# A 16-times-16-block matrix power kernel: one level of seven block products against 26 products of 4x4 by 4x2 blocks

## The chip, the cores and the metric

The kernel runs on one core of a Trainium2 chip. The metric is the device time of one execution in microseconds (us), smaller is better; the kernel before takes 1036.36 us as the median of 3 runs (1036.18 to 1036.38). TensorE is called PE in the rows, VectorE DVE, ScalarE ACT, GpSimd POOL, and SyncE SP.

## What is computed

The reference normalises each row of x (8 batches, 2048 nodes, 128 channels), takes its positive part h, and adds to x a graph convolution of order 3 with one adjacency matrix A (2048x2048) used twice:

```
h = relu(layernorm(x))
y = h W0 + (A h)(W1+W4) + (A A h)(W2+W5) + (A A A h)(W3+W6)
x + y
```

Both kernels compute it in Horner's order: U0 = h V3, then three hops U(k+1) = A U(k) + h V(2-k), and x is added at the last. U is 2048 nodes by 1024 columns (8 batches of 128 channels), held as 128x512 tiles (one block of 128 nodes, four batches), 32 of them, which the program calls units. Everything is float32; each factor is split into a high and a low part of a type that TensorE reads in one pass, and a product of two tiles is three matmuls: high times low, high times high, low times high.

## The kernel before

**Start.** For each of 32 units a 128x512 tile of x is loaded, normalised (DVE statistics, POOL subtraction of the mean, L436), transposed on TensorE (L495), split in two (L585, L721) and multiplied by four weight matrices (L512 to L514). ScalarE and VectorE take the results out of PSUM: two terms go to DRAM ("y_spill") by way of buffers that are the later tiles of A (`y_out`, slots 0 to 3 of `a_raw`), the others stay in SBUF.

**Hops.** A is seen as 2x2 quadrants of 8x8 blocks. Seven products a hop (`PRODUCTS`) replace the eight of the plain way. Each product takes a sum or difference of one or two quadrants of A (left side) and of U (right side) and adds its result to one or two quadrants of the next U. A product has 8 steps of 24 matmuls; a step uses one 128x1024 tile of A. Three hops are 168 steps and 4032 matmuls.

The work of a step t on each engine, in program order:
- SP loads the tiles of A three steps ahead (`load_a(t + 3)`, L363) into one of six slots of `a_raw`. In the first hop a left side of two quadrants takes two loads and a sum; the sum is written to DRAM (`a_sums`) by `keep_sum` and read back in the later hops.
- POOL adds the two tiles of A (`sum_left`, L445), and the two tiles of U for the next product's right side (`sum_right`, L460); in the last hop it also adds x (L468).
- ACT makes the high part of the next tile of A (`left_hi(t + 1)`, L626) and of a right side (`right_hi`, L645).
- DVE adds the last results from PSUM to U (`gather`, L752), makes the low part of A (`left_lo`, L727) and of right sides (`right_lo`, L732).
- PE runs `step(t)`, which waits for `a_ready` (the low part of A), for `r_ready` (right sides) and for its PSUM bank to be gathered.

Each engine works through its own queue in order, and waits on semaphores. A slot of `a_raw` comes free by what its content was: the second term of a sum after the addition, the tile of which high and low parts are made after `left_lo` and, where it is a sum, after its store to DRAM.

Of the kernel before, what the change touches and what calls it, by code (L numbers as in the profile page):

```python
# [34 lines left out]
STEPS = TOTAL * QB  # L35

EARLY = {12 + 2 * k: k for k in range(QB)}
QUADS = [(1, 0), (0, 0), (1, 1), (0, 1)]
FIRST = {q: min(r for r, p in enumerate(PRODUCTS) if q in p[4]) for q in QUADS}
FINAL = {q: max(r for r, p in enumerate(PRODUCTS) if q in p[4]) for q in QUADS}  # L40
LAST_READ = {q: max(r for r, p in enumerate(PRODUCTS) if q in p[2]) for q in QUADS}
# [10 lines left out]
def homes():

    at = [{(0, 0): 0, (0, 1): 1, (1, 0): 2, (1, 1): 3}]
    free = [4, 5, 6]
    for _ in range(HOPS):
        now = at[-1]
        at.append({(1, 0): free[0], (0, 0): free[1], (1, 1): free[2], (0, 1): now[1, 0]})
        free = [now[1, 1], now[0, 0], now[0, 1]]
    return at  # L60


HOME = homes()


def terms(t):

    return PRODUCTS[t // QB % NP]
# [10 lines left out]

def raw_slots():  # L80
# [17 lines left out]


def l_sums_before(t):  # L100
    return sum(loads(i) == 2 for i in range(t))


def kept_before(t, slot):

    return sum(loads(i) == 2 and RAW_SLOT[raw_before(i)] == slot for i in range(t))


PAIRED = [r for r, p in enumerate(PRODUCTS) if len(p[0]) == 2]


def r_sums_before(k):
    return sum(len(PRODUCTS[i // QB % NP][2]) == 2 for i in range(k))


def r_sum_slot(j):

    return 0 if j < QB else j % 2


def r_sum_older(j):

    if j <= QB:
        return j - 1
    return j - 2 if j > QB + 1 else -1


def prepared_at(t):

    n, s = divmod(t, QB)  # L130
    out = []
    if 2 <= s <= 5:
        out = [QB * (n + 1) + s - 2]
    elif s == 7:
        out = [QB * (n + 1) + 4, QB * (n + 1) + 5]
    elif s == 0 and n:
        out = [QB * n + 6, QB * n + 7]
    return [k for k in out if k < QB * TOTAL]


def x_added_at(t):

    n, s = divmod(t, QB)
    base = NP * (HOPS - 1)
    plan = {
        base - 2: (0, (0, 0, 0, 2, 2, 2, 1, 1)),
        base - 1: (8, (0, 0, 2, 1, 1, 2, 1, 1)),
        base: (16, (1, 1, 1, 1, 1, 1, 1, 1)),
        base + 3: (24, (0, 0, 2, 1, 1, 2, 1, 1)),
    }  # L150
    if n not in plan:
        return []
# [660 lines left out]
```

## Time and profile before

| | |
|---|---|
| median of 3 runs | 1036.36 us |
| the profiled execution | 1038.29 us, span 1036.3 us |
| TensorE busy | 1026.9 us, 99% of the span |
| VectorE busy | 653.6 us, 63% |
| ScalarE busy | 363.3 us, 35% |
| GpSimd busy | 368.7 us, 36% |
| moved by DMA | 194.21 MB |

The span runs from the first to the last instruction of the profiled execution. Busy time of TensorE counts overlapping matmuls once, so that a stretch in which it is always busy has as many microseconds busy as it is long. The start takes the first 118 us; the three hops follow, 305 us each.

### The profile page before, as it was taken

Reading aid. Unit: us, or ns where it says so; the run is one execution under the profiler, and the core shown is the slowest. Engines: PE = TensorE matmul, PEld = TensorE weight load, DVE = VectorE, ACT = ScalarE, POOL = GpSimd, SP = SyncE. Lnnn points to the kernel's source line nnn. Section 1 sums busy time; section 2 is a strip of 40 time slices with the busy share of each in tenths; the row PEclk is TensorE's granted clock in tenths of the full one; section 3 lists DMA queues with packets and bytes.
Section 4 is the critical chain, followed back from the end, with each engine's and each line's share of the span. In section 5 each row is a group of like instructions: output and inputs, shape, how many; then the busy total and the mean of one; then the engine's idle time right before and its main releaser. Section 6 shows DMA issues by size and latency. Waiting matters only on the chain.

```text
span 1036.3 us, 12599 instructions
## 1 busy us (share of the span) xinstructions
PE 1026.9 (99%) x4584; PEld 847.6 (82%) x4584; DVE 653.6 (63%) x1002; ACT 363.3 (35%) x603; POOL 368.7 (36%) x231
## 2 busy tenths in 40 slices
PE   9999999999999999999999999999999999999998
PEld 7877888878888888888888888888888888888887
DVE  6888567998778667556555455664665555555542
ACT  6999623323232332223322332233222322323221
POOL 3354116797466357201312013445611223312110
PEclk9999999999999999999999999999999999999999
DMA  5768736878997558722234222647523436434331
GB/s 181 248 229 302 264 135 232 296 284 286 345 308 258 212 174 315 273 94 90 101 102 180 86 100 79 241 168 295 192 102 119 146 102 221 135 122 153 142 112 71
DMA packets 62188, 194.21 MB, mean 187 GB/s; under 512 B 6448, under 2 KB 6448, under 8 KB 59824
## 3 DMA queue, kind: packets, MB, share of 16 engines
q1 hardware_dynamic: 51760, 164.06, 45.5%
q10 hardware_dynamic: 10368, 29.36, 7.4%
q8 instruction: 36, 0.59, 0.2%
q14 instruction: 24, 0.20, 0.1%
HBM read 145.16 MB, written 48.23 MB: 187 GB/s over the span
## 4 chain that ended last, share of the span: by engine, by line
PE 89%; ACT 3%; POOL 2%; issue 2%; DMA 2%; DVE 2%; SPq 0%; POOLq 0%; ACTq 0%; DVEq 0%
PE ps_proj L538 14%; PE ps_proj L540 14%; PE ps_proj L539 14%; PE ps_turn L538 13%; PE ps_turn L539 13%; PE ps_turn L540 13%; PE ps_proj L512 2%; PE ps_proj L514 2%; PE ps_proj L513 2%; DMA a_raw<-panels 1%; ACT a_raw L606 1%; POOL r_sum L460 1%; PE ps_turn L495 1%; PE ps_proj L568 1%; DVE a_lo L727 1%
## 5 line engine op out<-in xcount | busy, mean ns | idle before, releaser
L626 ACT ACTIVATE a_hi<-a_raw 128x1024 fp32r<-128x1024 f32 x168 | 178.4, 1062 | 637.9 <-PE ps_proj L540 310.1
L727 DVE TENSOR_TENSOR a_lo<-a_raw,a_hi 128x1024 fp32r<-128x1024 f32 x168 | 241.8, 1439 | 224.2 <-ACT a_hi L626 224.2
L460 POOL TENSOR_TENSOR r_sum<-u_blocks 128x512 f32<-128x512 f32 x120 | 180.6, 1514 | 425.7 <-DVE r_ring L732 425.7
L538 PE MATMUL ps_turn<-r_ring,a_hi 128*128 128x512 f32 x672 | 261.4, 389 | 0.0
L539 PE MATMUL ps_turn<-r_ring,a_hi 128*128 128x512 f32 x672 | 261.4, 389 | 0.0
L540 PE MATMUL ps_turn<-r_ring,a_lo 128*128 128x512 f32 x672 | 261.4, 389 | 0.0
L538 PE MATMUL ps_proj<-r_ring,a_hi 128*128 128x512 f32 x656 | 255.4, 389 | 0.7 <-DVE a_lo L727 0.7
L540 PE MATMUL ps_proj<-r_ring,a_lo 128*128 128x512 f32 x656 | 255.2, 389 | 0.0
L539 PE MATMUL ps_proj<-r_ring,a_hi 128*128 128x512 f32 x656 | 255.2, 389 | 0.0
L540 PEld LDWEIGHTS ps_turn<-r_ring,a_lo 128*128 128x128 f32 x672 | 126.2, 188 | 26.2
L538 PEld LDWEIGHTS ps_turn<-r_ring,a_hi 128*128 128x128 f32 x672 | 126.2, 188 | 26.2
L539 PEld LDWEIGHTS ps_turn<-r_ring,a_hi 128*128 128x128 f32 x672 | 126.2, 188 | 26.1
L538 PEld LDWEIGHTS ps_proj<-r_ring,a_hi 128*128 128x128 f32 x656 | 123.2, 188 | 27.0 <-issue 1.5
L540 PEld LDWEIGHTS ps_proj<-r_ring,a_lo 128*128 128x128 f32 x656 | 123.2, 188 | 25.6
L539 PEld LDWEIGHTS ps_proj<-r_ring,a_hi 128*128 128x128 f32 x656 | 123.2, 188 | 25.5
L445 POOL TENSOR_TENSOR a_raw<-a_raw 128x1024 f32<-128x1024 f32 x40 | 106.2, 2657 | 94.7 <-DMA a_raw<-panels 94.7
L752 DVE TENSOR_TENSOR u_blocks<-u_blocks,ps_turn 128x512 f32<-128x512 f32 x144 | 93.2, 681 | 73.6 <-PE ps_turn L540 73.6
L752 DVE TENSOR_TENSOR u_blocks<-u_blocks,ps_proj 128x512 f32<-128x512 f32 x144 | 93.1, 681 | 58.5 <-PE ps_proj L540 51.2
L732 DVE TENSOR_TENSOR r_ring<-r_sum,r_ring 128x512 fp32r<-128x512 f32 x120 | 113.1, 960 | 0.4 <-ACT r_ring L645 0.4
L645 ACT ACTIVATE r_ring<-r_sum 128x512 fp32r<-128x512 f32 x120 | 71.7, 617 | 5.4 <-POOL r_sum L460 5.4
L468 POOL TENSOR_TENSOR u_blocks<-u_blocks,a_raw 128x512 f32<-128x512 f32 x32 | 45.6, 1435 | 37.8 <-DMA a_raw<-x_units 37.8
L512 PE MATMUL ps_proj<-r_ring 128*128 128x512 f32 x128 | 53.1, 415 | 1.5 <-DVE r_ring L721 1.0
(52 smaller groups left out, 590.4 us busy)
## 6 DMA issues: line engine op xcount, KB each, us to landing
a_raw<-panels SPq DMA_DIRECT2D x128, 512.0 KB, 5.0
a_raw<-a_sums SPq DMA_DIRECT2D x80, 512.0 KB, 3.2
a_sums<-a_raw ACTq DMA_DIRECT2D x40, 512.0 KB, 5.0
u_blocks<-y_spill SPq DMA_DIRECT2D x18, 1024.0 KB, 7.2
y_spill<-a_raw SPq DMA_DIRECT2D x32, 512.0 KB, 3.0
a_raw<-x_units SPq DMA_DIRECT2D x48, 256.0 KB, 3.7
out<-u_blocks ACTq DMA_DIRECT2D x32, 256.0 KB, 2.0
x_more<-x_units SPq DMA_DIRECT2D x8, 256.0 KB, 3.7
```

The costliest lines, as they stand in the source:

```text
L445: nc.gpsimd.tensor_tensor(first, first, second, ALU.add if sign > 0 else ALU.subtract).then_inc(a_summed, 1)
L460: nc.gpsimd.tensor_tensor(r_sum[:, r_sum_slot(j), :], home(n // NP, used[0], blk), home(n // NP, used[1], blk), ALU.add if sign > 0 else A ...
L468: nc.gpsimd.tensor_tensor(gathered, gathered, x_res[:, k % 2, :], ALU.add).then_inc(x_added, 1)
L512: nc.tensor.matmul(bank, hi, v_lo, start=True, stop=False)
L538: nc.tensor.matmul(bank[:], hi, u_lo, start=jb == 0, stop=False)
L539: nc.tensor.matmul(bank[:], hi, u_hi, start=False, stop=False)
L540: last = nc.tensor.matmul(bank[:], lo, u_hi, start=False, stop=jb == QB - 1)
L626: nc.scalar.activation(a_hi[:, t % 2, :], a_raw[:, raw_slot(t, 0), :], ACT.Copy).then_inc(a_hi_ready, 1)
L645: nc.scalar.activation(r_ring[:, k % RING, 0, :], right_side(k), ACT.Copy).then_inc(r_hi_ready, 1)
L727: nc.vector.tensor_tensor(a_lo[:, t % 2, :], a_raw[:, raw_slot(t, 0), :], a_hi[:, t % 2, :].bitcast(F32), ALU.subtract).then_inc(a_ready, 1)
L732: nc.vector.tensor_tensor(r_ring[:, k % RING, 1, :], right_side(k), r_ring[:, k % RING, 0, :].bitcast(F32), ALU.subtract).then_inc(r_ready, 1)
L752: last = nc.vector.tensor_tensor(to, to, ps_hop[e % 4][:], ALU.add if into[q] > 0 else ALU.subtract)
```

## The change

The algorithm of a hop changes: A is seen as 4x4 blocks of 512x512 and U as 4x2 blocks of 512x512, and 26 products replace the 32 of the plain way. A product is now 2 steps of 24 matmuls, with four right-side tiles: 26 x 48 = 1248 matmuls a hop where there were 1344, 3744 in all where there were 4032.

- **Left sides** are sums of one to six blocks (64 blocks in 26 products). In the first hop POOL adds the first terms (`add_left`, three steps ahead) and DVE the fourth term, or the fifth and sixth (`add_left_late`, two steps ahead, at the end of its work of a step). The sums are kept in DRAM for the later hops as before.
- **Slots.** `a_raw` has five slots where it had six. `raw_slots` gives each term the slot that its rule takes to be free first. `load_a` runs four steps ahead.
- **Right sides** are made row by row in `r_sum`; some change the sum of the product before in place by one term instead of adding anew. Before the high part is taken, ACT copies a right side to PSUM as well (`ps_right`), and `right_lo` on DVE reads it there. `left_lo` still reads its tiles from SBUF.
- **Results.** Where the next product goes to almost the same blocks of U, a PSUM bank is not cleared but carried on (`carried`), and only the blocks that differ are gathered (`targets`): 37 block updates of four tiles a hop.
- U has two full homes, so the spilled terms are loaded eight blocks a hop, and all units of the start are stored alike (`next_apart` is gone). Tiles of x come in through `x_more` and three rows of `r_sum`.

```diff
-QB = NB // 2
+QB = NB // 4
 PRODUCTS = [
-    (((1, 1),), 0, ((1, 0), (0, 0)), -1, {(0, 0): 1, (1, 0): 1}),
...
+    ((43,), (31, 41), (31, 41)),
+    ((43, -34), (32, 41), (42, -31)),
+    ((23, 34, -31, -33), (32,), (-31, -32)),
+    ((13, 32, 43, -33), (31, -32), (-31,)),
+    ((23,), (21, 31), (21, 22, 31, 32)),
...
+    ((14, 22, -21, -24, -32, -41), (22,), (22,)),
 ]
+SP = 2
+STEPS = TOTAL * SP
-RAW = 6
+RAW = 5
-RING = 12
+RING = 8
+def late_adds(t):
+
+    return min(max(loads(t) - 3, 0), 2)
+
+
+def early_adds(t):
+    return loads(t) - 1 - late_adds(t)
 def raw_slots():
     slots, held, last = [], [], {}
+    free = [1, 2, 3, 4, 0]
     for t in range(STEPS):
         for i in range(loads(t)):
-            k = len(slots)
-            first = raw_before(NP * QB)
-            slot = (k + 4) % RAW if k < first else (k - first) % (RAW - 1)
+            among = range(RAW if t < NP * SP else RAW - 1)
+            slot = min((v for v in among if last.get(v) != (t, 0)), key=lambda v: free[v])
             held.append(last.get(slot))
             slots.append(slot)
-            last[slot] = (t, i, k)
+            last[slot] = (t, i)
+            free[slot] = 10 + t - 2 + 0.25 * i if i else 10 + t + (1 if loads(t) > 1 else 0)
     return slots, held
...
+                user, i = RAW_HELD[k]
+                if i > early_adds(user):
+                    sp.wait_ge(a_added_late, late_before(user) + i - early_adds(user))
+                elif i:
+                    sp.wait_ge(a_added, early_before(user) + i)
+                else:
+                    sp.wait_ge(a_ready, user + 1)
+                    if loads(user) > 1:
+                        sp.wait_ge(sum_kept[slot], 16 * kept_before(user + 1, slot))
...
+            def add_left(t):
+                into = a_raw[:, raw_slot(t, 0), :]
+                for i in range(1, early_adds(t) + 1):
+                    if i == 1:
+                        wait_raw(pool, t, 0)
+                    else:
+                        pool.wait_ge(a_added, early_before(t) + i - 1)
+                    wait_raw(pool, t, i)
+                    nc.gpsimd.tensor_tensor(into, into, a_raw[:, raw_slot(t, i), :],
+                                            ALU.add if lefts(t)[i] > 0 else ALU.subtract).then_inc(a_added, 1)
...
             def right_hi(k):
...
+                if right_by_psum(k):
...
+                    nc.scalar.activation(ps_right[k % 2][:], right_side(k), ACT.Copy)
                 if k >= RING:
-                    m, b = divmod(k - RING, QB)
-                    wait_step(act, QB * m + (6 if b < 4 else 7))
+                    wait_step(act, SP * (n - 2) + 1)
                 nc.scalar.activation(r_ring[:, k % RING, 0, :], right_side(k), ACT.Copy).then_inc(r_hi_ready, 1)
...
+            def add_left_late(t):
+                into = a_raw[:, raw_slot(t, 0), :]
+                for i in range(early_adds(t) + 1, loads(t)):
...
+                    wait_raw(dve, t, i)
+                    nc.vector.tensor_tensor(into, into, a_raw[:, raw_slot(t, i), :],
+                                            ALU.add if lefts(t)[i] > 0 else ALU.subtract).then_inc(a_added_late, 1)
...
             for t in range(STEPS):
-                if t >= 2:
-                    gather(t - 2)
+                if t:
+                    gather(2 * t - 1)
                 if t + 1 < STEPS:
                     left_lo(t + 1)
+                gather(2 * t)
                 for k in prepared_at(t):
                     right_lo(k)
+                if t + 2 < STEPS:
+                    add_left_late(t + 2)
```

`raw_slots` gives these slots to the terms of the first steps of four-term products (products 2 and 3, steps 4 to 7): 2, 0, 4, 0; then 4, 0, 1, 0; then 1, 0, 3, 0; then 3, 0, 2, 0. The second and the fourth term of each of the four tiles take slot 0. Products 8 (steps 16 and 17) and 15 (steps 30 and 31) likewise send two terms of a tile through one slot; product 25 (steps 50 and 51) sends five terms of a tile through two. The four-term products 12, 19 and 21 have a slot for each term. Products 7, 9, 14 and 16 have three terms.

Where the instructions stand now is shown at three places. First POOL at the beginning of the first hop, before: the tile additions `a_raw<-a_raw` (L445) each take two fresh tiles from two slots (the semaphores `a_landed` are numbered by slot), all six slots in turn, and right-side additions (L460) stand between them.

```order
L436 TENSOR_TENSOR r_sum<-r_sum,mean_var 128x512 [waits stats_ready]
L445 TENSOR_TENSOR a_raw<-a_raw 128x1024 [waits a_landed1,a_landed0]
L445 TENSOR_TENSOR a_raw<-a_raw 128x1024 [waits a_landed3,a_landed2]
L445 TENSOR_TENSOR a_raw<-a_raw 128x1024 [waits a_landed5,a_landed4]
L445 TENSOR_TENSOR a_raw<-a_raw 128x1024 [waits a_landed1,a_landed0]
L460 TENSOR_TENSOR r_sum<-u_blocks 128x512 [waits placed,kept,r_ready]
L445 TENSOR_TENSOR a_raw<-a_raw 128x1024 [waits a_landed3,a_landed2]
```

The same place now; the additions to a tile of A are L495, those of right sides L519.

```order
L495 TENSOR_TENSOR a_raw<-a_raw 128x1024 [waits a_landed2,a_landed1]
L519 TENSOR_TENSOR r_sum<-u_blocks 128x512 [waits placed,kept,r_ready,turned] x4
L495 TENSOR_TENSOR a_raw<-a_raw 128x1024 [waits a_landed4,a_landed3]
L495 TENSOR_TENSOR a_raw<-a_raw 128x1024 [waits a_landed0,a_landed2]
L495 TENSOR_TENSOR a_raw<-a_raw 128x1024 [waits a_landed4,a_added]
L495 TENSOR_TENSOR a_raw<-a_raw 128x1024 [waits a_landed0,a_landed4]
L495 TENSOR_TENSOR a_raw<-a_raw 128x1024 [waits a_landed1,a_added]
L519 TENSOR_TENSOR r_sum<-u_blocks 128x512 [waits kept,placed,r_hi_ready] x2
L495 TENSOR_TENSOR a_raw<-a_raw 128x1024 [waits a_landed0,a_landed1]
```

The first addition is that of step 2, behind it stand all four right-side rows of product 1, then the addition of step 3, and from the fourth row on steps 4, 5 and 6, each with one addition from slot 0.

Second, SP's loads of steps 4 to 6 in the kernel now (the loads L427 of tiles of A).

```order
L427 DMA a_raw<-panels 128x1024 [waits a_ready]
L427 DMA a_raw<-panels 128x1024 [waits a_added] x3
L427 DMA a_raw<-panels 128x1024 [waits a_added_late]
L427 DMA a_raw<-panels 128x1024 [waits sum_kept1,a_ready]
L427 DMA a_raw<-panels 128x1024 [waits a_added] x2
L427 DMA a_raw<-panels 128x1024 [waits a_added_late]
L427 DMA a_raw<-panels 128x1024 [waits sum_kept3,a_ready]
```

The three rows `a_added` after the first are the third and fourth term of step 4 and the first of step 5. Most loads now wait for an addition (`a_added` on POOL, `a_added_late` on DVE). At the matching place before, loads wait in pairs for the low part and store of a tile and for one addition.

```order
L363 DMA a_raw<-panels 128x1024 [waits sum_kept2,a_ready]
L363 DMA a_raw<-panels 128x1024 [waits a_summed]
L363 DMA a_raw<-panels 128x1024 [waits sum_kept4,a_ready]
L363 DMA a_raw<-panels 128x1024 [waits a_summed]
L363 DMA a_raw<-panels 128x1024 [waits sum_kept0,a_ready]
```

Third, DVE at steps 2 to 4 of the first hop, now. L756 is `add_left_late`, L762 `left_lo`, L768 `right_lo`, L788 `gather`.

```order
L768 TENSOR_TENSOR r_ring<-ps_turn,r_ring 128x512 [waits r_hi_ready] x2
L756 TENSOR_TENSOR a_raw<-a_raw 128x1024 [waits a_landed0,a_added]
L788 TENSOR_TENSOR u_blocks<-u_blocks,ps_proj 128x512 [waits gathered,hop_done,placed,kept]
L788 TENSOR_TENSOR u_blocks<-u_blocks,ps_proj 128x512
L762 TENSOR_TENSOR a_lo<-a_raw,a_hi 128x1024 [waits a_hi_ready]
L788 TENSOR_TENSOR u_blocks<-u_blocks,ps_proj 128x512 [waits gathered,hop_done,placed,kept]
L788 TENSOR_TENSOR u_blocks<-u_blocks,ps_proj 128x512
L768 TENSOR_TENSOR r_ring<-ps_turn,r_ring 128x512 [waits r_hi_ready] x2
L756 TENSOR_TENSOR a_raw<-a_raw 128x1024 [waits a_landed0,a_added]
```

Before, a step on DVE was one gather, one low part of A and at most two right sides.

```order
L752 TENSOR_TENSOR u_blocks<-u_blocks,ps_turn 128x512 [waits evicted,hop_done,placed,kept]
L752 TENSOR_TENSOR u_blocks<-u_blocks,ps_turn 128x512
L727 TENSOR_TENSOR a_lo<-a_raw,a_hi 128x1024 [waits a_hi_ready]
L732 TENSOR_TENSOR r_ring<-r_sum,r_ring 128x512 [waits r_hi_ready]
L752 TENSOR_TENSOR u_blocks<-u_blocks,ps_proj 128x512 [waits evicted,hop_done,placed,kept]
```

Now two gathers stand around the low part, and the late addition to the tile of two steps on is last in the step; both fourth terms shown come from slot 0.

## Rows read from the trace of the kernel before

**Rows 1.** The page: busy time of the engines, and the granted clock in 40 slices.
```profile
PE 1026.9 (99%) x4584; PEld 847.6 (82%) x4584; DVE 653.6 (63%) x1002; ACT 363.3 (35%) x603; POOL 368.7 (36%) x231
PEclk9999999999999999999999999999999999999999
```

**Rows 2.** Busy time by stretch: us of each engine, clock, DMA share, GB/s.
```profile
0.00:118.00 118.00, 112.61 (x554) 91.37 (x555) 93.35 (x387) 101.36 (x274) 48.47 (x47) 1.00 0.70 239
118.00:423.00 305.00, 304.27 (x1342) 251.35 (x1341) 227.31 (x204) 88.98 (x113) 172.87 (x80) 1.00 0.74 262
423.00:728.00 305.00, 305.00 (x1348) 252.62 (x1347) 167.81 (x209) 88.55 (x112) 76.94 (x57) 1.00 0.41 145
...
62.00:97.00 35.00, 32.31 (x153) 24.39 (x152) 28.63 (x126) 32.54 (x100) 16.26 (x14) 1.00 0.79 267
```

**Rows 3.** Timeline: start us, duration us; first matmul of the hops, two one triple apart.
```profile
117.64 0.39 PE L538 MATMUL ps_turn<-r_ring,a_hi 128*128 128x512 f32 x1
...
500.20 0.39 PE L540 MATMUL ps_proj<-r_ring,a_lo 128*128 128x512 f32 x1
...
500.88 0.39 PE L540 MATMUL ps_proj<-r_ring,a_lo 128*128 128x512 f32 x1
```

**Rows 4.** Timeline of PE: transposes of units 16, 17 and 31.
```profile
58.35 0.60 PE L495 MATMUL ps_turn<-ident,a_raw 128*128 128x128 f32 x4
...
61.54 0.60 PE L495 MATMUL ps_turn<-ident,a_raw 128*128 128x128 f32 x4
...
111.67 0.66 PE L495 MATMUL ps_turn<-ident,r_sum 128*128 128x128 f32 x4
```

**Rows 5.** Waits, first hop (118 to 423 us): total us, times, longest.
```profile
POOL a_raw L445 <- DMA a_raw<-panels: 94.7, 24, 23.4
...
PE ps_proj L538 <- DVE a_lo L727: 0.7, 2, 0.6
```

**Rows 6.** One line's instructions each: ns shortest/median/longest, first and last start.
```profile
L445 POOL TENSOR_TENSOR a_raw<-a_raw x28: 2387/2486/3469, 135.0 to 301.1; 128x1024 f32<-128x1024 f32 x28
L460 POOL TENSOR_TENSOR r_sum<-u_blocks x41: 1283/1300/2272, 421.3 to 726.0; 128x512 f32<-128x512 f32 x41
L727 DVE TENSOR_TENSOR a_lo<-a_raw,a_hi x56: 1225/1226/2074, 424.9 to 724.1; 128x1024 fp32r<-128x1024 f32 x56
L752 DVE TENSOR_TENSOR u_blocks<-u_blocks,ps_proj x48: 673/681/689, 423.2 to 710.6; 128x512 f32<-128x512 f32 x48
L626 ACT ACTIVATE a_hi<-a_raw x168: 1060/1061/1093, 107.9 to 1022.2; 128x1024 fp32r<-128x1024 f32 x168
L645 ACT ACTIVATE r_ring<-r_sum x120: 612/613/717, 51.6 to 991.0; 128x512 fp32r<-128x512 f32 x120
```

**Rows 7.** Timeline, 223 to 228 us, DVE and POOL.
```profile
223.15 2.72 DVE L727 TENSOR_TENSOR a_lo<-a_raw,a_hi 128x1024 fp32r<-128x1024 f32 x1 [0.69 <-ACT a_hi L626]
...
224.76 2.27 POOL L460 TENSOR_TENSOR r_sum<-u_blocks 128x512 f32<-128x512 f32 x1
...
225.80 1.77 DVE L732 TENSOR_TENSOR r_ring<-r_sum,r_ring 128x512 fp32r<-128x512 f32 x1
...
226.98 2.86 POOL L445 TENSOR_TENSOR a_raw<-a_raw 128x1024 f32<-128x1024 f32 x1
```

**Rows 8.** DMA issues: first row of the first hop, second of 423 us on.
```profile
a_raw<-panels SPq DMA_DIRECT2D x100, 512.0 KB, 5.3
...
a_raw<-a_sums SPq DMA_DIRECT2D x80, 512.0 KB, 3.2
```

**Rows 9.** The chain that ended last: start, us, what; first hop, and its end.
```profile
183.13 4.84 DMA a_sums<-a_raw
188.03 0.33 SPq L363
188.41 6.05 DMA a_raw<-panels
...
1033.16 0.69 DVE u_blocks L752
```

More of the change, by code:

```diff
@@ L34 @@
 TOTAL = HOPS * NP
[L35 to L41, printed above, removed]
+SP = 2
+STEPS = TOTAL * SP
+BLOCKS = [31, 41, 42, 32, 21, 22, 12, 11]
 LK = 4 * 2 * P
-RAW = 6
+RAW = 5
 XIN = 4
@@ L48 @@
 WARM = 40
-RING = 12
[L52 to L68, printed above, removed]
-def loads(t):
-    return len(terms(t)[0]) if t < NP * QB else 1
+RING = 8
+EARLY = {18 + 2 * k: k for k in range(QB)}
@@ new lines, in signs, with minus, carried, targets @@
+def signs(blocks):
+    return {abs(b): 1 if b > 0 else -1 for b in blocks}
+def minus(one, other):
+    out = {b: one.get(b, 0) - other.get(b, 0) for b in {**one, **other}}
+    return {b: out[b] for b in sorted(out) if out[b]}
+def carried(r):
+    if r + 1 == NP:
+        return False
+    here, after = signs(PRODUCTS[r][2]), signs(PRODUCTS[r + 1][2])
+    apart = minus(here, after)
+    return len(apart) < len(here) and all(abs(f) == 1 for f in apart.values())
+def targets(r):
+    here = signs(PRODUCTS[r][2])
+    return minus(here, signs(PRODUCTS[r + 1][2])) if carried(r) else here
@@ new lines, with lefts @@
+R_SUMS = right_sums()
+FIRST = {b: min(r for r in range(NP) if b in targets(r)) for b in BLOCKS}
+FINAL = {b: max(r for r in range(NP) if b in targets(r)) for b in BLOCKS}
+LAST_READ = {b: max(r for r in range(NP)
+                    if PRODUCTS[r][1] == (b,) or any(b in (one, two) for one, two, _ in R_SUMS[r])) for b in BLOCKS}
+def lefts(t):
+    return PRODUCTS[t // SP % NP][0]
+def loads(t):
+    return len(lefts(t)) if t < NP * SP else 1
+def late_adds(t):
+    return min(max(loads(t) - 3, 0), 2)
@@ L97 @@
 RAW_COUNT = [RAW_SLOT[:k + 1].count(RAW_SLOT[k]) for k in range(len(RAW_SLOT))]
-def l_sums_before(t):
-    return sum(loads(i) == 2 for i in range(t))
+SUMMED = [r for r, p in enumerate(PRODUCTS) if len(p[0]) > 1]
 def kept_before(t, slot):
[L106 to L118, printed above, removed]
@@ L121, in r_sum_older @@
[L121 to L125, printed above, removed]
-def prepared_at(t):
[L130 to L152, printed above, removed]
-    start, counts = plan[n]
-    start += sum(counts[:s])
-    return list(range(start, start + counts[s]))
+    return sum(loads(i) > 1 and RAW_SLOT[raw_before(i)] == slot for i in range(t))
@@ new lines, in r_adds_before, with y_plan @@
+def r_adds_before(k):
+    n, j = divmod(k, QB)
+    each = [len(R_SUMS[i % NP]) for i in range(n + 1)]
+    return QB * sum(each[:n]) + j * each[n]
+def prepared_at(t):
+    n, h = divmod(t, SP)
+    return [QB * (n + 1) + 2 * h + i for i in range(2) if n + 1 < TOTAL]
+def y_plan():
+    plan = {}
+    for hop in range(1, HOPS):
+        for b in sorted(BLOCKS, key=lambda b: FIRST[b]):
+            t = SP * (NP * (hop - 1) + LAST_READ[b] + 1)
+            while t in plan:
+                t += 1
+            plan[t] = (hop, b)
+    return plan
@@ new lines, with x_plan @@
+Y_PLAN = y_plan()
+def x_plan():
+    from_step = {b: t + 3 for t, (hop, b) in Y_PLAN.items() if hop == HOPS - 1}
+    to_do = [(SP * (NP * (HOPS - 1) + FIRST[b]) + row // 2, b, row) for b in BLOCKS for row in range(QB)]
+    plan = []
+    for t in range(min(from_step.values()), STEPS):
+        ready = sorted(e for e in to_do if from_step[e[1]] <= t)
+        for e in ready[:2 if ready and ready[0][0] <= t + 3 else 1]:
+            plan.append((t, e[1], e[2]))
+            to_do.remove(e)
+    return plan
@@ L470, in _ @@
+                nc.gpsimd.tensor_tensor(into, into, x_res[:, k % 2, :], ALU.add).then_inc(x_added, 1)
             centre(0)
@@ L564, in last_pass @@
+                        nc.tensor.matmul(bank, hi, u_lo, start=j == 0 and not more, stop=False, skip_group_check=more)
+                        nc.tensor.matmul(bank, hi, u_hi, start=False, stop=False, skip_group_check=more)
+                        last = nc.tensor.matmul(bank, lo, u_hi, start=False, stop=j == QB - 1, skip_group_check=more)
                     last.then_inc(hop_done, 1)
```

477 lines of the change are left out of this document (227 added, 250 removed), and 6 rows, old and new, of the table PRODUCTS.

## The prediction

> **What bounds the kernel now.** I read the page first: TensorE is busy for 99% of the span and its granted clock is in the top tenth in all 40 slices, the 2.4 GHz level [rows 1]. The windows by stretch show where the rest is: the first 118 us lose 5.4 us of TensorE, the first hop 0.7, the second nothing [rows 2]. The timeline gives the price of a matmul: the last of a triple starts at 500.20 and the next such one at 500.88, so one costs 0.68 / 3 = 0.2267 us. The hops begin at 117.64 us; 4032 x 0.2267 = 914.0 us later is 1031.6, and the last gather starts at 1033.16 [rows 3, 9]. The kernel is TensorE's, nearly to the microsecond.
>
> The view of waits says how near the others are. In the first hop TensorE waited 0.7 us for the low part of A, while POOL waited 94.7 us for tiles of A to land [rows 5]. So the supply of tiles runs with little in hand although nobody suffers from it yet.
>
> **The change, TensorE alone.** 3744 matmuls x 0.2267 = 848.6 us: 65.3 us less. A step is 24 matmuls, 5.44 us, a product 10.88, a hop 282.9.
>
> **The start.** Transposes of two units in a row are 3.2 us apart (58.35, 61.54), yet unit 31 comes 14 units after unit 17 at 111.67: 50.1 us instead of 44.8, a loss of 5.3 [rows 4]. ScalarE is 93% busy there (32.54 of 35 us) and TensorE 92% [rows 2]. The change takes from ScalarE the split stores of eight units and four early right sides. I take 3.7 of the 5.3 back: hops begin at 113.9 (bounds 112.3 and 117.6).
>
> **Later hops.** DVE has per hop 52 low parts at 1.23, 104 right sides from PSUM and 148 gathers, both at the 0.68 of an operation with an operand in PSUM [rows 6]: 64 + 71 + 101 = 236 of 282.9 us. In a product with two targets a step is 4 x 0.68 + 1.23 + 2 x 0.68 = 5.3 of 5.44, which just fits. ScalarE has 52 x 1.06 + 208 x 0.61 = 182 us. Its copy into PSUM is in no row: nearest is 0.61 for the same size into SBUF; twice that would add 63 us a hop to an engine that still has 100 free. POOL has 96 x 1.30 = 125 us. All hide under TensorE; I add 3 us for both hops together, mostly where x is added.
>
> **The first hop** decides. Its 26 products load 128 tiles of A (96 before) and add 76 of them, 58 on POOL and 18 on DVE. Two resources are short.
>
> *The slots.* In steps 4 to 7 the second and fourth term of each tile share slot 0. For each step slot 0 then goes through: SP wakes and issues (the store had landed at 187.97, the transfer starts at 188.41: 0.44 us [rows 9]); the tile lands; POOL adds it, 2.45; SP issues again; lands again; DVE adds, 1.25. A late addition reads two SBUF operands of 1024 columns as the low part does, which takes 1.23 [rows 6]. With 0.3 for wakings a step costs 2 x 0.44 + 2.45 + 1.25 + 0.3 + 2D = 4.9 + 2D. The landing time D is 3.2 us in quiet stretches and 5.3 in the first hop of before [rows 8]. Of the two rounds one runs beside another load and a store, the other nearly alone, so I take D = 4.0, a little under the middle: 12.9 us a step where TensorE needs 5.44, a loss of 7.5. D of 3.2 or 5.3 makes it 5.9 or 10.1.
>
> Carried through the hop, with TensorE's ideal time as the base:
> - Steps 2 to 4. Slots for steps 2 and 3 come free only when the spills have landed. Behind step 2's addition POOL has four right sides (5.2 us) before it adds step 3's tile, whose second slot step 4 needs. Landing of step 2 at about 122, additions to 124.5, right sides to 129.9, step 3's to 132.4, then a landing and two additions: the low part of step 4 is ready near 143.4, where 113.9 + 21.8 = 135.7 was due. Loss 7.7.
> - Steps 5, 6, 7: 3 x 7.5 = 22.4. Together 30.
> - Steps 16 to 19 (products 8 and 9): the four-term tile of step 17 loses the full 7.5. Step 16 starts with a lead and loses 3. The three-term tiles behind (18, 19) have two slots, each a round of 0.44 + 4.0 + 0.1 + 2.45 = 7.0 plus about 2 of queueing behind the other addition: 3.5 each. Together 17.
> - Steps 30 to 33, the same pattern: 16.
> - Steps 38 to 45 have a slot for each term: 3 in all.
> - Steps 50 and 51: five terms through two slots, about 6.5 a round, 16 us a tile: 5 at the first (a lead is there), 12 at the second. Together 17.
> - Eight loads of 1 MB for the next hop stand in SP's queue among these: 3.
>
> Sum 86 us, and with D at 3.2 or 5.3 about 60 and 113. Light products cannot win this back, as TensorE then runs at its own pace and nothing is ahead of it by more than four steps.
>
> *What queues behind.* A late addition that waits for its tile holds on DVE the gather and the low part of the following step. TensorE needs that low part, but it is of the tile that was added one step earlier, so the chain above already has it; the gather has a step and a half of room. On SP a load that waits for a slot holds all loads behind it; in steps 4 to 7 the ones behind are of the same chain. ScalarE's right sides now also wait for a PSUM buffer to be read by DVE two rows before; in the order of a step that row is long done.
>
> *The clock.* No row of this kernel has TensorE waiting for several us, so none shows the price of a pause. Nothing is the lower bound; at the upper one the clock falls to 1.2 GHz for one step after each of the five groups, 5 x 5.44 = 27 us more. As every row is at the top level I take 1 us a group, 5. The Trainium skill ("TensorE: Matmul & The Clock Gate", What's actually happening) says that an array that has idled gets half of its pulses until activity releases it; by that the pauses above cost something beyond the wait. No row of before shows it.
>
> **The sum.** 113.9 + 848.6 + 86 + 3 + 5 + 3.2 for the end (1033.16 to the span's 1036.3) = 1059.7. The profiled span of before, 1036.3, agrees with the median of 1036.36, so no correction: 1060 us, 24 slower.
>
> **Rival A: the SBUF port is the limit, not the slots (faster).** At 224.76 a right-side addition on POOL takes 2.27 instead of its 1.30, as the low part on DVE that ends at 225.87 is before it; DVE's next, at 225.80, takes 1.77 and ends 0.54 after POOL's, which ended at 227.03 [rows 6, 7]. Two such operations of POOL and DVE with both operands in SBUF take turns, not shares. The Trainium skill ("SBUF — State Buffer", Who interferes with whom) states this as an exclusive lock against DVE instructions with two SBUF inputs, and that one operand in PSUM avoids it; the trace agrees (0.67 to 0.69 for every gather). In the first hop the turns add up to 58 x 2.4 + 96 x 1.28 + 70 x 1.05 = 336 us, where TensorE needs 283. With some 7 us done ahead the loss is 46, and the whole 113.9 + 848.6 + 46 + 3 + 3.2 = 1015. It holds if tiles come earlier than I think; against it speaks that a slot in steps 4 to 7 is used twice. Slots give no gain over before once their loss exceeds about 63 us, thus with D above some 3.3.
>
> **Rival B: everything hides (faster).** 113.9 + 848.6 + 3 + 3.2 = 969. TensorE hid a POOL busy for 173 of 305 us in the first hop [rows 2]; but the turns alone exceed 283 us.
>
> **Rival C: loaded transfers (slower still).** First-hop loads rise by a third. If D is 5.3 and the clock falls after pauses: 113.9 + 848.6 + 113 + 3 + 15 + 3.2 = 1097.
>
> **Rival D: the later hops stall on DVE (slower).** Its step fits by 0.14 us. If ScalarE's PSUM copy or the turns with POOL push it over by 0.5 us in all 104 steps, 52 us more: 1112. The low part at 1.23 median speaks against it [rows 6].
>
> **How the numbers follow.** Chances: the forecast 0.60 (its own range 1035 to 1082), A 0.16, B 0.09, C 0.11, D 0.04. The range must reach A and nearly C: 1012 to 1094; outside it are B, D and half of C. A run is told from no change at about 0.2%, 2 us. Faster takes A, B and 0.01 of the forecast's lower end: 0.26. Within 0.2%: 0.04. Slower: 0.70.
>
> **What would show it.** Right, if the first hop lasts 360 to 380 us and the others 283 to 286; if TensorE waits for `a_lo` in steps 4 to 7, 16 to 19, 30 to 33, 50 and 51; if in steps 5 to 7 the late additions of DVE (L756) come about 13 us apart with a load of slot 0 before each; if D is near 4. A is right if POOL and DVE are never idle in the first hop. B if TensorE is. The forecast is wrong if these additions come less than 9 us apart, or if TensorE's steps in the second hop are longer than 5.5 us.

## The result and the profile after

The changed kernel takes 1084.48 us (median of 4 runs, 1083.50 to 1086.12); the kernel before, beside it on the same chip, takes 1036.27 (1036.01 to 1036.38). The ratio is 1.0467, with a 95% interval of 1.0449 to 1.0485: 48 us slower. The forecast was 1060, 24 slower, with a range of 1012 to 1094. The sign held and the size did not: the loss is twice the forecast.

The profiled execution has a span of 1083.2 us. Its page, against [rows 1] (busy us, share of the span, instructions; then the granted clock in 40 slices):

```profile
PE 993.0 (92%) x4296; PEld 811.9 (75%) x4296; DVE 809.0 (75%) x1300; ACT 583.5 (54%) x1019; POOL 645.9 (60%) x417
PEclk9999887997998999886999999999999999999999
```

TensorE is no longer the bound of the whole: 92% busy for 99% before. All clock losses lie in slices 5 to 19, which are the first hop. The windows (length, busy us and instructions of PE, PEld, DVE, ACT and POOL, granted clock, DMA share, GB/s), against [rows 2]:

```profile
0.00:112.00 112.00, 109.56 (x553) 91.32 (x554) 90.10 (x375) 95.87 (x246) 42.22 (x43) 1.00 0.82 228
112.00:515.00 403.00, 318.43 (x1254) 252.92 (x1253) 268.82 (x322) 166.60 (x264) 308.14 (x158) 0.89 0.65 229
515.00:798.00 283.00, 283.00 (x1250) 234.43 (x1249) 226.04 (x305) 163.59 (x261) 150.75 (x111) 1.00 0.42 150
798.00:1081.00 283.00, 281.96 (x1244) 233.21 (x1243) 224.00 (x299) 157.41 (x251) 144.81 (x105) 1.00 0.39 134
```

The two later hops are TensorE's alone: no idle time, clock 1.00, 566.0 us for both where 2 x 282.9 = 565.8 is needed. Everything that was lost is in the first hop: from 111.85 to about 514.0, 402.2 us instead of 282.9, so 119.3 too many. Of the 403 us of the window TensorE is idle for 84.6; most of the other 35 are matmuls at a lower clock (318.4 busy, 282.9 needed).

The view of waits of that stretch (us in total, times, longest), against [rows 5]:

```profile
ACT a_hi L653 <- DVE a_raw L756: 124.9, 16, 18.8
POOL a_raw L495 <- DMA a_raw<-panels: 92.9, 25, 16.4
PE ps_proj L600 <- DVE a_lo L762: 83.4, 19, 15.5
DVE a_raw L756 <- DMA a_raw<-panels: 52.8, 9, 13.5
```

TensorE's wait for the low part of A has grown from 0.7 to 83.4 us. It is not DVE that is slow: behind its low part stands the high part, behind that the late addition, and behind that a tile that lands. The chain, in steps 5 to 7 (start, us, what; a DMA piece runs from the release of the slot to the landing):

```profile
141.00 1.14 DVE a_raw L756
...
142.16 4.67 DMA a_raw<-panels
...
146.96 2.40 POOL a_raw L495
...
149.38 3.13 DMA a_raw<-panels
...
152.60 1.55 DVE a_raw L756
154.16 4.71 DMA a_raw<-panels
...
159.01 2.41 POOL a_raw L495
161.44 3.14 DMA a_raw<-panels
...
164.67 1.51 DVE a_raw L756
...
176.71 1.54 DVE a_raw L756
...
178.27 1.06 ACT a_hi L653
...
179.36 2.33 DVE a_lo L762
...
181.73 0.79 PE ps_proj L600
```

A slot is released, filled, added by POOL, filled again, added by DVE, and released: 4.7 + 2.4 + 3.1 + 1.5 and some 0.3 of wakings. From 152.60 to 164.67 to 176.71 that is 12.0 us a step, where TensorE needs 5.44. The timeline of TensorE shows four of the 17 waits that exceed 1.2 us (in brackets the idle time ahead and what ended it), and at 510 us the clock coming back:

```profile
132.89 0.80 PE L600 MATMUL ps_proj<-r_ring,a_hi 128*128 128x512 f32 x1 [8.85 <-DVE a_lo L762]
156.54 0.79 PE L600 MATMUL ps_proj<-r_ring,a_hi 128*128 128x512 f32 x1 [4.20 <-DVE a_lo L762]
305.81 0.50 PE L600 MATMUL ps_proj<-r_ring,a_hi 128*128 128x512 f32 x1 [3.55 <-DVE a_lo L762]
506.25 0.79 PE L600 MATMUL ps_proj<-r_ring,a_hi 128*128 128x512 f32 x1 [15.47 <-DVE a_lo L762]
...
510.25 0.63 PE L600 MATMUL ps_proj<-r_ring,a_hi 128*128 128x512 f32 x1
510.68 0.57 PE L601 MATMUL ps_proj<-r_ring,a_hi 128*128 128x512 f32 x1
...
511.31 0.40 PE L600 MATMUL ps_proj<-r_ring,a_hi 128*128 128x512 f32 x1
511.55 0.39 PE L601 MATMUL ps_proj<-r_ring,a_hi 128*128 128x512 f32 x1
```

Each step that begins behind a wait of 4 to 15 us runs its first 6 to 13 matmuls 0.427 us apart instead of 0.227, which is the 1.2 GHz level; that makes the step 1.5 to 3.0 us longer. Step 51 keeps that until 511. From 511.31 to 511.55 it is back at the 2.4 GHz level.

There is a second kind of wait, which the slots don't explain. Ahead of steps 38 and 39, the chain goes through POOL's right sides:

```profile
384.85 2.55 POOL r_sum L519 x2
387.40 3.40 POOL a_raw L495
...
390.88 2.40 POOL a_raw L495
...
393.31 2.31 DVE a_raw L756
...
395.63 4.63 DMA a_raw<-panels
...
400.43 2.38 POOL a_raw L495
...
406.32 2.30 DVE a_lo L762
...
408.66 0.80 PE ps_proj L600
```

On POOL's timeline 14 right-side additions in a row fill 365.58 to 387.37; an addition of a tile, 2.40 alone, takes 3.40 behind one of DVE, and DVE's takes 2.31 behind POOL's. Both wait for each other's turn and for the slots.

In the chain to step 51, which has the longest wait, one landing stands out:

```profile
478.16 8.86 DMA a_raw<-panels
```

Its load runs beside another one, a store, and a load of 1 MB of the spilled terms that SP had issued at 476.79.

### The profile page after: what moved, and what is told of

Read it like the earlier page. It is cut to its first block, busy times and chain, and to the rows that moved or that the text cites. A ratio compares the mean times of both kernels' runs of the same rounds, so it can differ in the third digit from the quotient of the medians.

```text
span 1083.2 us, 13459 instructions
## 1 busy us (share of the span) xinstructions
PE 993.0 (92%) x4296; PEld 811.9 (75%) x4296; DVE 809.0 (75%) x1300; ACT 583.5 (54%) x1019; POOL 645.9 (60%) x417
## 4 chain that ended last, share of the span: by engine, by line
PE 69%; DMA 11%; POOL 9%; issue 4%; DVE 4%; ACT 1%; POOLq 0%; ACTq 0%; DVEq 0%
PE ps_proj L600 20%; PE ps_proj L601 20%; PE ps_proj L602 20%; DMA a_raw<-panels 11%; POOL a_raw L495 6%; POOL r_sum L519 3%; PE ps_proj L573 2%; PE ps_proj L575 2%; PE ps_proj L574 2%; DVE a_raw L756 2%; DVE a_lo L762 1%; PE ps_turn L556 1%; DVE u_blocks L788 1%; PE ps_proj L607 1%; DMA y_spill<-a_raw 0%
## 5 line engine op out<-in xcount | busy, mean ns | idle before, releaser
L600 PE MATMUL ps_proj<-r_ring,a_hi 128*128 128x512 f32 x1248 | 500.3, 401 | 84.6 <-DVE a_lo L762 83.4
L601 PE MATMUL ps_proj<-r_ring,a_hi 128*128 128x512 f32 x1248 | 496.4, 398 | 0.0
L602 PE MATMUL ps_proj<-r_ring,a_lo 128*128 128x512 f32 x1248 | 495.5, 397 | 0.0
L653 ACT ACTIVATE a_hi<-a_raw 128x1024 fp32r<-128x1024 f32 x156 | 165.4, 1060 | 444.0 <-PE ps_proj L602 285.4
L788 DVE TENSOR_TENSOR u_blocks<-u_blocks,ps_proj 128x512 f32<-128x512 f32 x444 | 292.6, 683 | 115.1 <-PE ps_proj L602 114.8
L600 PEld LDWEIGHTS ps_proj<-r_ring,a_hi 128*128 128x128 f32 x1248 | 241.3, 193 | 145.4 <-DVE a_lo L762 91.9
L519 POOL TENSOR_TENSOR r_sum<-u_blocks 128x512 f32<-128x512 f32 x180 | 259.9, 1461 | 131.5 <-ACT r_ring L675 131.0
L602 PEld LDWEIGHTS ps_proj<-r_ring,a_lo 128*128 128x128 f32 x1248 | 240.8, 193 | 51.6
L601 PEld LDWEIGHTS ps_proj<-r_ring,a_hi 128*128 128x128 f32 x1248 | 241.2, 193 | 50.1
L762 DVE TENSOR_TENSOR a_lo<-a_raw,a_hi 128x1024 fp32r<-128x1024 f32 x156 | 227.1, 1456 | 57.4 <-ACT a_hi L653 57.4
L768 DVE TENSOR_TENSOR r_ring<-ps_turn,r_ring 128x512 fp32r<-128x512 f32 x308 | 198.2, 682 | 16.4 <-ACT r_ring L675 16.4
L495 POOL TENSOR_TENSOR a_raw<-a_raw 128x1024 f32<-128x1024 f32 x58 | 147.9, 2552 | 94.2 <-DMA a_raw<-panels 92.9
L672 ACT ACTIVATE ps_turn<-r_sum 128x512 f32<-128x512 f32 x248 | 144.5, 583 | 24.8 <-POOL r_sum L519 20.9
L675 ACT ACTIVATE r_ring<-r_sum 128x512 fp32r<-128x512 f32 x252 | 155.0, 615 | 0.0
L519 POOL TENSOR_TENSOR r_sum<-r_sum,u_blocks 128x512 f32<-128x512 f32 x72 | 108.4, 1515 | 28.5 <-ACT r_ring L675 25.7
L519 POOL TENSOR_TENSOR r_sum<-u_blocks,r_sum 128x512 f32<-128x512 f32 x36 | 48.7, 1373 | 69.0 <-ACT r_ring L675 69.0
L756 DVE TENSOR_TENSOR a_raw<-a_raw 128x1024 f32<-128x1024 f32 x18 | 28.5, 1581 | 62.0 <-DMA a_raw<-panels 52.8
```

The lines of the kernel that those rows point to most:

```text
L495: nc.gpsimd.tensor_tensor(into, into, a_raw[:, raw_slot(t, i), :], ALU.add if lefts(t)[i] > 0 else ALU.subtract).then_inc(a_added, 1)
L519: nc.gpsimd.tensor_tensor(into, first, second, ALU.add if sign > 0 else ALU.subtract).then_inc(r_added, 1)
L600: nc.tensor.matmul(bank, hi, u_lo, start=j == 0 and not more, stop=False, skip_group_check=more)
L601: nc.tensor.matmul(bank, hi, u_hi, start=False, stop=False, skip_group_check=more)
L602: last = nc.tensor.matmul(bank, lo, u_hi, start=False, stop=j == QB - 1, skip_group_check=more)
L653: nc.scalar.activation(a_hi[:, t % 2, :], raw, ACT.Copy).then_inc(a_hi_ready, 1)
```

## The experiments

For the first hop I compare its length: 402 us after, 283 needed.

**Filling TensorE's pauses.** Transposes into a PSUM bank that is free, as many as fit the waits seen, keep TensorE busy ahead of 15 steps:

```diff
+FILL = {2: 63, 5: 30, 6: 35, 7: 38, 17: 51, 18: 18, 19: 16, 25: 25, 31: 50, 33: 20, 38: 23, 39: 16, 43: 32, 50: 37, 51: 110}
...
+                for _ in range(FILL.get(t, 0)):
+                    nc.tensor.transpose(ps_proj[:, 0, 0:P], ident[:], ident[:])
                 pe.wait_ge(a_ready, t + 1)
```

> Before 15 steps of the first hop at which TensorE waited in the changed kernel, TensorE gets as many 128x128 transposes of the identity into an unused PSUM bank as fill the wait by its length (2.2 to 15.5 us at 0.14 us each); nothing else changes. Clock theory: the granted clock of the first hop, 0.85 to 0.97 by stretch, goes to 1.00 and the steps after each wait, 1.7 to 3.2 us longer now, run in 5.44 us; since TensorE sets the pace between the groups of waits, some 17 us go: 1067 us. Rival: the slow steps are hidden by the same chain of loads, or the transposes come too late and hold TensorE up: 1081 or more.

Measured: 1086.46 us, ratio 1.0462 [1.0429, 1.0496]; span 1083.9. The clock of the first hop rose from 0.89 to 0.97, and nothing came of it. The late additions came at the same pace:

```profile
153.51 1.46 DVE L759 TENSOR_TENSOR a_raw<-a_raw 128x1024 f32<-128x1024 f32 x1 [7.44 <-DMA a_raw<-panels]
165.79 1.26 DVE L759 TENSOR_TENSOR a_raw<-a_raw 128x1024 f32<-128x1024 f32 x1 [6.67 <-DMA a_raw<-panels]
177.59 1.62 DVE L759 TENSOR_TENSOR a_raw<-a_raw 128x1024 f32<-128x1024 f32 x1 [6.39 <-DMA a_raw<-panels]
```

12.3 and 11.8 us apart. A slow step inside a stretch that the chain of slots sets costs nothing. Where TensorE did gain, the time was given back: with step 2 faster, step 4 begins at 144.59 us instead of 146.75, but the load that began at 142.16 and took 4.67 now takes longer,

```profile
141.34 6.35 DMA a_raw<-panels
```

and step 5 begins at 157.38 instead of 156.54. Over the whole hop the steps behind the last wait of each group lost 14.5 us to the clock, and lose about 4 with the pauses filled; the hop is as long as before (402.8 us). The transposes themselves were in the way at one step only, 43, by 1.6 us. The idea that the missing time could be had back at the clock falls. Why the loads take longer no run isolates; I take it that earlier loads meet more others.

**The slots.** The slot of each load comes from a table worked out with guesses of when slots come free. In the changed kernel it gives slot 0 to the second and the fourth term of each tile in steps 4 to 7. One guess is altered:

```diff
-            free[slot] = 10 + t - 2 + 0.25 * i if i else 10 + t + (1 if loads(t) > 1 else 0)
+            free[slot] = 10 + t - 2 + 0.25 * i if i else 10 + t - 0.5
```

```
step          4             5             6             7             50
after         2, 0, 4, 0    4, 0, 1, 0    1, 0, 3, 0    3, 0, 2, 0    1, 4, 3, 4, 3, 4
altered       2, 0, 4, 1    0, 3, 4, 1    3, 2, 4, 1    2, 0, 4, 1    2, 0, 3, 1, 0, 3
```

> Only the table of slots changes: the planner's estimate of when the slot of a sum's first tile comes free is 1.5 steps earlier (t - 0.5 instead of t + 1), so the terms of a four-term tile are spread over more slots; loads, additions and waits are as many. Slot theory: two terms of one tile no longer share a slot, the period of 12.1 us in steps 5 to 7 falls below 9, and of the 66 us lost in the three groups of products 2 and 3, 8 and 9, 15 and 16 at least 30 go: 1050 us or less. Port theory (turns of VectorE and GpSimd at the SBUF port set the first hop): the turns stay the same, at most 5 us go: 1079 or more.

Measured: 1049.32 us, ratio to before 1.0099 [1.0073, 1.0124]; 35 us faster than the changed kernel from one line. The chain of waits in steps 5 to 7:

```profile
147.26 2.15 DVE a_raw L756
...
149.43 7.17 DMA a_raw<-panels
...
156.69 2.13 DVE a_raw L756
...
158.84 7.43 DMA a_raw<-panels
...
166.36 1.81 DVE a_raw L756
```

The slot that sets the pace, slot 1, now takes one load and one addition a step, not two: 9.4 and 9.7 us instead of 12.0, though not below the 9 that was expected. The load takes 7.2 to 7.4 us, beside two others and a store (256 GB/s in the first hop, 229 before the edit). The first hop is 366 us long; 83 above what TensorE needs remain. Of its gain, steps 2 to 7 give 10 us, 16 to 19 give 9, 30 to 33 give 6, and 50 and 51 give 4.

**A sixth slot.** The room comes from one right-side buffer and the spare x buffer, so that right sides are summed in the wrong rows and the output is not the reference's. The places that x is loaded to and the wait for the new slot change with it.

```diff
-RAW = 5
+RAW = 6
...
-    free = [1, 2, 3, 4, 0]
+    free = [1, 2, 3, 4, 0, 0.5]
...
-        r_sum = sb("r_sum", [P, QB, W])
+        r_sum = sb("r_sum", [P, QB - 1, W])
```

> Six slots of tiles of A where there were five; to make room r_sum has three rows instead of four, so right sides are summed in the wrong rows and the output is not the reference's, with the same number of additions, loads and waits. Slot theory: the first hop, 403 us, falls by at least 35 us, to some 1040 us in all; what stays over 283 us is then mostly the port's. Port theory: the additions are the same, less than 8 us go: 1075 or more.

Measured: 1050.95 us, ratio 1.0115 [1.0072, 1.0158]. 33 us go, close to the 35 expected at the least and to what the new table does. A sixth slot buys about the same as a better use of five.

**Half of each load.** From step 4 of the first hop only half the columns are loaded; everything else runs as it did, on wrong data.

```diff
-                    sp.dma_start(a_raw[:, RAW_SLOT[k], :], tile).then_inc(a_landed[RAW_SLOT[k]], 16)
+                    cols = LK // 2 if 4 <= t < NP * SP else LK
+                    sp.dma_start(a_raw[:, RAW_SLOT[k], 0:cols], tile[:, 0:cols]).then_inc(a_landed[RAW_SLOT[k]], 16)
```

> The changed kernel with every load of a tile of A in the first hop, from step 4 on, moving only the first half of its columns (256 KB instead of 512 KB), so that the output is not the reference's; additions, slots and waits stay. Slot theory: a round of steps 5 to 7 has one landing next to another (4.7 us with its issue) and one alone (3.1); with half the bytes the first falls by 1.0 to 1.5, the second by 0.3 to 0.7, so the period goes from 12.1 to about 10.4 us and the whole by 15 to 30 us: 1053 to 1068. Port theory: no change, 1080 or more.

The profiled execution took 1066.37 us (span 1064.6, 19 less, within the 1053 to 1068 expected); the one further execution took 1143.42, so there is no ratio and the number is a weak one. What the trace shows of single landings:

```profile
149.44 2.55 DMA a_raw<-panels
...
152.08 2.12 DVE a_raw L757
154.22 4.12 DMA a_raw<-panels
...
158.47 2.37 POOL a_raw L496
160.86 2.60 DMA a_raw<-panels
...
163.55 2.09 DVE a_raw L757
```

Half the bytes take only 0.5 to 0.6 us off these landings (3.13 to 2.6, 4.7 to 4.1), and 0.9 off the next (3.79 at 165.66). DVE's late addition takes 2.1 us where it took 1.5, so that the additions come 11.5 and then 11.0 us apart, not the 10.4 expected. At most a fifth of a landing goes with half of the bytes, so the number of rounds through a slot counts more than their size.

**Without the right sides' additions.** In the first hop products 1 to 25 take their right sides from a block of U as it stands, so 92 additions of POOL are gone and the output is not the reference's.

```diff
+def skipped(k):
+    return QB <= k < QB * NP
...
+                if skipped(k):
+                    return
```

> The right-side additions of products 1 to 25 of the first hop are left out (92 additions of 128x512 on GpSimd, about 120 us at the port); a tile of U is split in their place, so the output is not the reference's. Slot theory: the waits in steps 4 to 7, 16 to 19, 30 to 33 and 50 to 51 have no right-side addition in their chain and stay; the smaller ones at steps 25, 38, 39 and 43, 14 us together with 8 us of slow clock behind them, go, and the delay of step 2 shrinks by 4: about 1058 us. Port theory: 120 us of turns less takes 60 us or more: 1023 or less.

Measured: 1063.86 us, ratio 1.0239 [1.0200, 1.0278]; 21 faster, near what the slot theory gave. The late additions stay where the slots put them:

```profile
160.82 1.23 DVE L764 TENSOR_TENSOR a_raw<-a_raw 128x1024 f32<-128x1024 f32 x1 [6.50 <-DMA a_raw<-panels]
172.84 1.23 DVE L764 TENSOR_TENSOR a_raw<-a_raw 128x1024 f32<-128x1024 f32 x1 [6.65 <-DMA a_raw<-panels]
```

12.0 apart, with POOL's busy time in the hop halved (308 to 159 us) and DVE's addition at 1.22 instead of 1.5. So in steps 5 to 7 the slots are alone. Outside them TensorE's waits shrink: 8.85 to 3.85 us before step 2, 3.55 to 1.01 before step 25, 5.25 to 2.52 before step 50. The wait before step 43 stays (4.47 and 4.30), with no right-side addition ahead of it. Rival A, with POOL and DVE as the limit, falls as the sole cause: without 92 x 1.3 = 120 of its 336 us of turns, 216 are left for the 283 us that TensorE needs, and the hop should have hidden them; it still lasts about 381.

**The same with the new table.**

> The new table of slots together with the first hop's right-side additions left out (output not the reference's). With the old table these additions were worth 21 us. If after the slots GpSimd and the port are what is left, they are worth more now, 25 to 35 us on the 1047 us of the new table: 1012 to 1022. If the slots still set the pace, it is again 21 or less: 1026 or more.

The edit is both edits above. Measured: 1026.07 us, ratio 0.9880 [0.9833, 0.9927], again not the reference's output. 23 less than with the new table alone, about what it was with the old one (21) and between the two expectations. The two parts add up: 35 for the slots, 21 to 23 for the right sides, and 58 us of the first hop's excess are still there.

**Low parts of the right sides from SBUF again.**

```diff
         def right_by_psum(k):
-            return k >= QB
+            return False
...
-                            pool.wait_ge(r_hi_ready, older + 1)
+                            pool.wait_ge(r_ready, older + 1)
```

> One part of the change undone: right_lo reads its right side from r_sum in SBUF instead of ScalarE's copy in PSUM, the copies (308) are gone, and GpSimd may overwrite a row of r_sum only when the low part is made. VectorE then has 100 more operations in the first hop that take turns with GpSimd, 54 us of turns more. Slot theory: the chains of steps 4 to 7, 16 to 19, 30 to 33, 50 to 51 have few right sides in them, the first hop grows by less than 10 us: 1075 to 1093. Port theory: 25 us or more on the first hop: 1108 or more. Later hops: if VectorE's turns stay hidden, they stay at 283 us each.

Measured: 1122.10 us, ratio 1.0805 [1.0777, 1.0833]; 38 slower than the changed kernel. The groups by line from 112 to 560 us (busy us, mean ns of one, idle ahead and its cause):

```profile
L768 DVE TENSOR_TENSOR r_ring<-r_sum,r_ring 128x512 fp32r<-128x512 f32 x88 | 111.4, 1296 | 13.6 <-ACT r_ring L675 13.2
L519 POOL TENSOR_TENSOR r_sum<-u_blocks 128x512 f32<-128x512 f32 x68 | 123.7, 1840 | 13.4 <-DVE r_ring L768 13.4
```

The low part takes 1.30 us in the mean with both operands in SBUF and 0.68 from PSUM, and POOL's right sides 1.84. In the first hop of the changed kernel POOL's group has a mean of 1.64. The first hop is 432.8 us long, 31 more than in the changed kernel, though the late additions of steps 4 to 7 are still 12 us apart; the later hops do not stay at 282.9 but take 286.1 each, as TensorE waits there for right sides. So reading from PSUM is a part of the change that pays, and more turns at the port cost time in the first hop even while slots limit it. The edit has a second half, that POOL may overwrite a row only when its low part is made; POOL's idle 13.4 us above come from it, and its share of the 38 is not separated. The Trainium skill ("SBUF — State Buffer", Who interferes with whom) says that GpSimd and a DVE instruction with two SBUF inputs exclude each other and that a PSUM operand avoids this; this trace agrees, with 1.30 and 0.68 us for the same operation.

**Without carrying products in PSUM.**

```diff
-    if r + 1 == NP:
-        return False
+    return False
```

> One part of the change undone: no bank is carried over, every product's result is added to each of its blocks, 59 block updates of four tiles a hop instead of 37. VectorE has 88 gathers of 0.68 us more a hop, 60 us: in the later hops 236 + 60 = 296 us of work, without turns, where TensorE needs 283. If VectorE then becomes the limit there: later hops 296 to 310 us each, the whole 1110 to 1140 us. If TensorE stays the limit of the later hops: they stay at 283, and only the first hop grows, by up to 20 us: 1083 to 1103.

Measured: 1124.66 us, ratio 1.0827 [1.0782, 1.0872]; 40 slower. Here the later hops suffer most: they last 296.6 and 297.6 us where they need 282.9, as expected if VectorE becomes the limit there, and the first hop grows by 10 (window of the middle one, columns as above):

```profile
560.00:840.00 280.00, 271.78 (x1176) 218.92 (x1175) 264.95 (x371) 156.16 (x246) 165.37 (x110) 1.00 0.41 142
```

DVE is busy for 265 of 280 us. TensorE is idle for 8 of them by this view; by its 1176 matmuls at 0.2267 us it did 267 us of work. With 59 instead of 37 updates of blocks a hop, a stall of rival D's kind comes about, 28 us in both later hops; carrying is what keeps DVE under TensorE.

**New slots with pauses filled.** The new table and transposes ahead of ten steps:

> The new table of slots, and transposes of the identity into an unused PSUM bank in front of ten steps at which TensorE waited with it (2.0 to 10.5 us each). With the old table such filling gave nothing. If the slow clock is hidden by the same chain of loads here too: 1047 to 1051. If with fewer slot waits TensorE paces more of the hop, up to 8 us go: 1039 to 1043.

Measured: 1049.83 us, ratio 1.0110 [1.0079, 1.0141], at a clock of 0.997. No gain over 1.0099 [1.0073, 1.0124], where up to 8 us had been possible. At two steps the transposes ended after the low part was ready, by 1.0 and 1.8 us, so that a gain of 3 us could hide in this, not one of 8: the clock is not a cost of that size there either.

**Towards a better kernel.** The new table, and product 25 starts from the sum that product 24 has stored, so that each of its tiles has five loads for six:

```diff
-    ((14, 22, -21, -24, -32, -41), (22,), (22,)),
+    ((22, -21, -24, -32, 0), (22,), (22,)),
```

> The new table of slots (its estimate for a term's slot 0.35 steps a place instead of 0.25), and the six-term sum of product 25 made of four blocks and of the stored sum of product 24, which holds two of its terms (14 - 41): one load and one GpSimd addition fewer in each of steps 50 and 51. On GpSimd 2 additions of 2.4 us go and on the slots two rounds; with the new table TensorE waited 5.3 and 10.6 us at these steps. Slot theory: 5 to 8 us go, 1040 to 1044 us. Rival, that these steps wait for GpSimd's backlog from before or for the stored sum: 1047 or more.

Measured: 1041.41 us (10 runs), ratio 1.0030 [1.0016, 1.0045]. TensorE's last two waits of the hop were 5.32 and 10.56 with the new table alone and are 2.90 and 6.08 here; as the table changed too, what the saved loads alone give is not separated. Then the same with one late addition a tile instead of up to two and pauses filled at nine steps:

> e10_best with the last addition of each three-term tile moved from GpSimd to VectorE (8 tiles, 2.4 us of GpSimd less and 1.2 us of VectorE more for each; the five-term tiles give one back), and with transposes of the identity before nine steps at which TensorE waited in e10_best. If GpSimd's backlog is what those waits come from, some 3 to 8 us go: 1033 to 1038 us, level with the kernel before or just ahead. If VectorE's own place in the step holds the addition up as long as GpSimd did: 1041 or more.

Measured: 1045.00 us, ratio 1.0073 [1.0052, 1.0094]: no gain, and the expectation missed. It does not judge the late addition: before steps 6, 7 and 38 the transposes ended 1.3, 2.5 and 4.3 us after the low part was ready and held TensorE up themselves. No version that computes the whole sum beats the kernel before; the best is 4 us behind and has won back 44 of 48.

## Why the prediction was right in sign and wrong in size

**Start and later hops.** Hops begin at 111.85, just outside the bounds of 112.3 and 117.6 around the forecast 113.9. Both later hops were given 3 us beyond TensorE and took 0. The copy into PSUM, bounded from a row of SBUF, is 0.58 us. The end, from the last gather on, is 3.2 as forecast. These steps held nearly and together made the forecast 5 us too long.

**The slots.** The chain was named before it was seen: the period of slot 0 was put at 12.9 us and is 12.0; one round next to another load takes 4.7 from release to landing and the other 3.1, against 4.4 for both (0.44 + 4.0). Step 7 begins 31.8 us late (30 forecast for steps 2 to 7), 16 to 19 lose 17.5 (17), 30 to 33 lose 16.8 (16). The 30 is in part luck, as two errors cancel: step 4 begins 13.1 us late where 7.7 was forecast, since TensorE waits 8.85 us before step 2 already and runs that step at the lower clock, and the steps from there to 7 add 18.7, not 22.4. The new table and the sixth slot show that the slots cost: 35 and 33 us.

**The step that failed** is the sum of the first hop, 86 for the slots and 5 for the clock, 91 in all. It is 119.3, and the hop lasts 402 us and not 360 to 380. Three terms of it were mis-sized:

- "Steps 38 to 45 have a slot for each term: 3 in all." Steps 38, 39, 43, and 25, which was in no term, lose 14.3. A slot for each term is not enough when POOL has 14 right sides ahead of the tile and DVE and POOL take turns. Without those additions the wait before step 25 falls from 3.55 to 1.01 us, and both before 38 and 39 from 3.24 and 2.31 to at most 1.28. The wait before step 43 stays at 4.3: its slots go from one tile to the next, through DVE's addition, a landing and POOL's addition.
- "Steps 50 and 51: 17", with 3 for the eight loads of 1 MB. They lose 22.9; one landing in their chain, beside such a load, takes 8.86 us where 4.0 was taken.
- The clock, at 1 us a group, 5, for which no row spoke. What the lateness of the groups above leaves is 16 us (119.3 less 31.8, 17.5, 16.8, 14.3 and 22.9), and 14.5 us of it lie in seven steps behind a wait, which run at the lower clock: 1.6 to 2.9 us each. The Trainium skill ("TensorE: Matmul & The Clock Gate", What's actually happening) says that an idle array gets half its pulses until activity frees it; the rows at 506 and 510 us agree. But with the pauses filled most of these 14.5 us went and the waits grew by as much, so this is where the lost time shows, rather than a cost that could be removed by itself.

11 + 3 + 11 for these terms, 3 for small ones, less 5 for start and later hops, is the 23 us between the forecast and the span.

Behind the terms stands one error of method: slots (the forecast) and turns at the port (rival A) were priced as two ways in which the hop could go, of which one would decide. They act in the same hop, at different steps, and their losses add. Taking away the right sides' additions gives 21 us with the old slots and 23 with the new ones; reading the low parts' operand from SBUF costs 31 in the first hop.

**The rivals.** A fell as sole cause, POOL being busy for 308 of 403 us of the first hop, and stands as a part. B fell at once. C had the wrong price for a landing (5.3 where it is 3.1 and 4.7) and the right direction. D did not happen, and happens when the carrying is undone.

**Open.** How much of the right sides' 21 to 23 us is GpSimd's own time and how much its turns with DVE was not separated. 58 us above 283 remain in the first hop with both parts mended; I read them as landings, which grow to 7 us once more loads run at once, but no run removes that alone. That halved loads took 19 us off the one execution of that kind fits this reading and does not prove it.

## What to carry to other kernels

Where buffers are reused inside one unit of work, write down the chain of one buffer (release, landing, use, landing, use) and divide by the consumer's pace; look at the table that assigns buffers before trusting their number, since here one changed guess was worth as much as a buffer more. When two resources are both short in a stretch, add their losses step by step instead of giving each a scenario of its own. A saving is worth what the other engines let through: in both later hops all of it arrived, 22 us each, and in the first 22 us were taken out and 119 put back into waits and a lower clock.

## What was not expected of the hardware

The landing of a 512 KB tile depends on its company more than on its bytes: 3.1 us from release nearly alone, 4.7 beside another load and a store, 7.2 to 7.4 beside two loads and a store, 8.86 beside a load of 1 MB, and half the bytes save 0.5 to 0.9. The clock was at 1.2 GHz after each wait of 4.2 us and more; of the shorter ones it fell after 2.31 us before step 39 (0.43 between matmuls) and not after 3.24 before step 38 (0.23). It was 0.43 between matmuls at 510.25 and 0.24, the 2.4 GHz level, from 511.31, and holding it up changed no time. ScalarE writes 128x512 into PSUM in 0.58 us, no slower than into SBUF (0.61).
